# The last two batches' feed-forward by token tile, with the convolution taps folded into the weights

## What was changed

For batches 0 and 1 the feed-forward stays as it was. For batches 2 and 3 it works on one tile of 128 tokens at a time, with the tokens on the partitions and the 512 hidden channels along the free axis. The convolution is moved into the first product: the three taps are spread over the partitions (taps_spread), multiplied into the quantised weights (fold_taps) and split into a high and a low part (fold_high, fold_low). The quantised tokens are multiplied with three matrices, the identity and the identity shifted by one token either way, which gives the tokens transposed and shifted (near_transposed); they are split as well (tile_high, tile_low). Ten products of 512 columns for a tile (one of them adds the bias) then give its hidden values behind the convolution (tile_up). The row maximum is one reduction, and the rounded values are transposed for the second product. The attention chain of batch 3, which worked on both tiles in each call, is made of calls for one tile; first_sum is shown as the example. The order of the calls is new on all engines from the start on, and 11 warming products are left of 48. The buffers of the folded taps and of the shifted tokens lie in tensors whose first contents are no longer needed.

```diff
+        taps_raw = P[0][:, 0:6, :].rearrange("p a b -> p (a b)").rearrange("p (k f) -> p k f", k=3)
+        taps_hi, taps_lo = (G[:, 0:12, :].rearrange("p a b -> p (a b)").rearrange("p (k f) -> p k f", k=3) for G in (G_hi, G_lo))
+        near_hi, near_lo = ([G[:, 12:15, :].rearrange("p a b -> p (a b)"), vg[:, 0:3, :].rearrange("p a b -> p (a b)")]
+                            for G, vg in ((G_hi, wvg_hi), (G_lo, wvg_lo)))
+        bias_row = P[0][0:1, 12:14, :].rearrange("p a b -> p (a b)")
...
-            "P1": [("XT", 2)] + [("PAIR", n, k) for n in batches for k in range(1, HH, 2)] + [("H1", 2), ("H1", 3)],
-            "DEC": [("G", 0)] + [("UNIT", n, s) for n in batches for s in range(S)] + [(use, N - 1) for use in ("XQ",) + late_d],
-            "M": [("G", 1)] + [("UNIT", n, s) for n in batches for s in range(S)] + [("H3", 3)],
-            "Y": [("G", 2)] + [("Y", n) for n in batches] + [(use, N - 1) for use in late_c],
+                 + [("H", 2, 0), ("H", 3, 0)],
+            "P0": [("XT", 1)] + [("PAIR", n, k) for n in batches for k in range(0, HH, 2)] + [("TAPS", k) for k in (0, 2)] + [("H", 2, 1), ("H", 3, 1)],
+            "P1": [("XT", 2)] + [("PAIR", n, k) for n in batches for k in range(1, HH, 2)]
+                  + [("TAPS", k) for k in (1, 3)] + [("QT", d, t) for d in range(2, N) for t in range(NT)],
+            "DEC": [("G", 0)] + [("UNIT", n, s) for n in batches for s in range(S)] + [("WARM", 0)],
+            "M": [("G", 1)] + [("UNIT", n, s) for n in batches for s in range(S)]
+                 + [(use, last, 1) for use in late_c + ("XQ", "DOWN")],
+            "Y": [("G", 2)] + [("Y", n) for n in batches] + [(use, last, 0) for use in late_c + ("XQ", "DOWN")],
...
+            def shift_matrices():
+                pool.memset(shifts[:, :, :], 0.0).then_inc(pads_set, 1)
+                pool.wait_ge(pads_set, 1)
+                pool.wait_ge(early_loaded, 16)
+                pool.tensor_copy(shifts[:, 1, :], id_f).then_inc(pads_set, 1)
+                pool.tensor_copy(seqs(shifts[:, 0, :])[:, :, 1:L], seqs(id_f)[:, :, 0:L - 1]).then_inc(pads_set, 1)
+                pool.tensor_copy(seqs(shifts[:, 2, :])[:, :, 0:L - 1], seqs(id_f)[:, :, 1:L]).then_inc(pads_set, 1)
...
+            def fold_low(k):
+                pool.wait_ge(taps_high, k + 1)
+                pool.tensor_tensor(taps_lo[:, k, :], taps_raw[:, k, :], taps_hi[:, k, :].bitcast(F32), ALU.subtract).then_inc(taps_low, 1)
...
+            def fold_high(k):
+                bank = bank_of["TAPS", k]
+                act.wait_ge(bank.read, bank.number["TAPS", k])
+                for use in (("PAIR", 3, HH - 2), ("PAIR", 3, HH - 1)):
+                    bank_of[use].wait(act, use)
+                act.activation(taps_hi[:, k, :], taps_raw[:, k, :], ACT.Copy).then_inc(taps_high, 1)
+            def copy_bias_row():
+                bank = bank_of["TAPS", 3]
+                bank.wait(act, ("TAPS", 3))
+                act.wait_ge(pM.filled, pM.number["UNIT", 2, S - 1])
+                bank.done(act.activation(bias_row, bank.t[0:1, :], ACT.Copy))
...
+            def tile_high(f):
+                bank, t = bank_of["XQ", *f.key], f.tiles[0]
+                bank.wait(act, ("XQ", *f.key))
+                if f.n == 2:
+                    for use in (("PAIR", 3, HH - 2), ("PAIR", 3, HH - 1), ("GATE1", 3)):
+                        bank_of[use].wait(act, use)
+                else:
+                    before = bank_of["H", f.n - 1, t]
+                    before.wait(act, ("H", f.n - 1, t))
+                f.then(act.activation(near_tokens(f, 0), bank.t[:, 0:384], ACT.Copy), "xq_hi")
+            def tile_tanh(f):
+                bank, t = bank_of["H", *f.key], f.tiles[0]
+                bank.wait(act, ("H", *f.key))
+                f.then(act.activation(hidden(f), bank.t[:, :], ACT.Tanh, scale=0.5), "tanh")
+            def tile_integers(f):
+                bank, t = bank_of["QT", *f.key], f.tiles[0]
+                bank.wait(act, ("QT", *f.key))
+                down = DOWN_BEFORE[f]
+                down_bank = bank_of["DOWN", *down]
+                down_bank.wait(act, ("DOWN", *down))
+                bank.done(act.activation(qi[:, :, col(t)], bank.t[:, :].rearrange("p (c l) -> p c l", c=FB), ACT.Copy, bias=-MAGIC))
...
-            def first_sum(c):
-                bank = bank_of["ACC", c]
-                bank.wait(dve, ("ACC", c))
-                bank.done(dve.scalar_tensor_tensor(flat(r1[c % 2][:, :, :]), flat(x_s[:, mine(c), :]), 2.0, bank.t[:, 0:W], ALU.mult, ALU.add))
...
+            def first_sum(g):
+                bank = bank_of["ACC", *g.key]
+                bank.wait(dve, ("ACC", *g.key))
+                a, b = g.tiles[0], g.tiles[-1] + 1
+                bank.done(dve.scalar_tensor_tensor(flat(r1[g.i][:, a:b, :]), flat(x_s[:, NT * g.n + a:NT * g.n + b, :]), 2.0,
+                                                   bank.t[:, 0:128 * (b - a)], ALU.mult, ALU.add))
...
+            def fold_taps(k):
+                bank = bank_of["TAPS", k]
+                bank.wait(dve, ("TAPS", k))
+                dve.wait_ge(pM.filled, pM.number["UNIT", 2, S - 1])
+                bank.done(dve.tensor_tensor(taps_raw[:, k, :], bank.t[:, :], w1[:, :].bitcast(F32), ALU.mult))
+            def tile_low(f):
+                bank, t = bank_of["XQ", *f.key], f.tiles[0]
+                f.wait(dve, "xq_hi")
+                bank.done(dve.tensor_tensor(near_tokens(f, 1), bank.t[:, 0:384], near_tokens(f, 0).bitcast(F32), ALU.subtract))
+            def tile_silu(f):
+                bank = bank_of["H", *f.key]
+                f.wait(dve, "tanh")
+                bank.done(dve.scalar_tensor_tensor(hidden(f), hidden(f), 1.0, bank.t[:, :], ALU.add, ALU.mult))
+            def tile_largest(f):
+                bank, t = bank_of["H", *f.key], f.tiles[0]
+                dve.wait_ge(bank.read, bank.number["H", *f.key])
+                f.then(dve.tensor_reduce(um[f.i][:, t:t + 1], hidden(f), AX.X, ALU.max, apply_absolute_value=True), "um")
+            def tile_step(f):
+                t = f.tiles[0]
+                f.wait(dve, "um")
+                f.then(dve.tensor_scalar(ud[f.i][:, t:t + 1], um[f.i][:, t:t + 1], 2e-5, 1.0 / 127.0, ALU.max, ALU.mult), "ud")
+            def tile_step_inverse(f):
+                t = f.tiles[0]
+                f.wait(dve, "ud")
+                f.then(dve.reciprocal(us[f.i][:, t:t + 1], ud[f.i][:, t:t + 1]), "us")
+            def tile_output_scale(f):
+                t = f.tiles[0]
+                f.wait(dve, "ud")
+                f.then(dve.tensor_scalar(um[f.i][:, t:t + 1], ud[f.i][:, t:t + 1], half_w2[:, :], None, ALU.mult), "uscale")
+            def tile_round(f):
+                t = f.tiles[0]
+                f.wait(dve, "us")
+                f.then(dve.tensor_scalar(hidden(f), hidden(f), us[f.i][:, t:t + 1], MAGIC, ALU.mult, ALU.add), "rounded")
+            def tile_sum(f):
+                bank, t = bank_of["DOWN", *f.key], f.tiles[0]
+                f.wait(dve, "uscale")
+                bank.wait(dve, ("DOWN", *f.key))
+                dve.wait_ge(x3_ready.sem, x3_ready.at(f.n - 2)) if f.n - 2 < 2 else None
+                bank.done(dve.scalar_tensor_tensor(r3[f.i][:, t, :], bank.t[:, 0:128], um[f.i][:, t:t + 1], x2[f.i][:, t, :],
+                                                   ALU.mult, ALU.add))
+            def tile_stats(f):
+                bank, t = bank_of["DOWN", *f.key], f.tiles[0]
+                dve.wait_ge(bank.read, bank.number["DOWN", *f.key])
+                f.then(dve.bn_stats(st_d[f.i][:, t, :], r3[f.i][:, t, :]), "stats")
+            def tile_mean(f):
+                t = f.tiles[0]
+                f.wait(dve, "stats")
+                f.then(dve.bn_aggr(mv_d[f.i][:, t, :], st_d[f.i][:, t, :]), "mean")
+            def tile_apply(f):
+                t = f.tiles[0]
+                f.wait(dve, "rs")
+                f.then(dve.tensor_scalar(x_s[:, NT * f.n + t, :], r3[f.i][:, t, :], mv_d[f.i][:, t, 0:1], rs_d[f.i][:, t:t + 1],
+                                         ALU.subtract, ALU.mult), "stored")
...
+            def near_transposed(f):
+                bank = bank_of["XQ", *f.key]
+                quantised[f].wait(pe, "xq")
+                pe.wait_ge(pads_set, 4)
+                bank.turn(pe, ("XQ", *f.key))
+                bank.fill(pe.matmul(bank.t[:, 0:384], xq[f.i][:, f.tiles[0], :], flat(shifts[:, :, :]), start=True, stop=True))
+            def taps_spread(k):
+                bank = bank_of["TAPS", k]
+                pe.wait_ge(w1_ready, 1)
+                bank.turn(pe, ("TAPS", k))
+                for c in range(FB):
+                    src = fcw[:, c, k:k + 1] if k < 3 else fcb[:, c:c + 1]
+                    last = pe.transpose(bank.t[:, col(c)], src.broadcast_to([128, 128]), id_f)
+                bank.fill(last)
+            def tile_up(f):
```

(169 more changed lines are left out.)

1129 lines of the change are left out of this document (509 added, 620 removed).

## The program it belongs to

```python
def _layernorm(x, g, b): ...            # mean and variance of the last axis
def attn(x): ...                        # gated state-space layer, a memory, + residual
def xattn(Q, K, V, pad_mask):           # Q @ Wq + bq, masked softmax, out @ Wo + bo, layernorm
    ...

def act_quant(x):
    scale = 127.0 / jnp.clip(jnp.max(jnp.abs(x), axis=-1, keepdims=True), 1e-05)
    return jnp.clip(jnp.round(x * scale), -128, 127) / scale

def weight_quant(w):
    scale = 1.0 / jnp.clip(jnp.mean(jnp.abs(w)), 1e-05)
    return jnp.clip(jnp.round(w * scale), -1, 1) / scale

def bit_linear(x, w):
    return jnp.einsum('bsd,hd->bsh', act_quant(x), weight_quant(w))

def ffn(x, w1, conv_w, conv_b, w2):     # x 128 wide, hidden 512 wide
    h = bit_linear(x, w1)
    h = depthwise_conv1d(h, conv_w, conv_b)     # three taps along the sequence of 64 tokens
    return bit_linear(h * sigmoid(h), w2)

x = _layernorm(x + attn(x))
x = _layernorm(x + xattn(x, ctx_1024, ctx_1024, mask))
x = _layernorm(x + ffn(x, w1, conv_w, conv_b, w2))
```

## Where the time went without the edit

| | before |
| --- | --- |
| time, median of 3 runs | 163.8 us (163.75 to 165.35) |
| span of the profiled execution, slowest core | 161.8 us |
| spans of the 8 cores | 157.5 to 161.8 us |
| TensorE busy | 136.3 us, 84% |
| VectorE busy | 107.0 us, 66% |
| ScalarE busy | 97.3 us, 60% |
| GpSimd busy | 55.4 us, 34% |
| chain that ended last, share by engine | PE 62%, DVE 17%, DMA 7%, ACT 5% |

### Profiler output for the unedited kernel

The page is one execution under the profiler, slowest core; times in us unless marked ns, Lnnn a source line. Parts: engine busy times, 40 slices in busy tenths (PEclk is TensorE's granted clock), DMA queues, the critical chain, the costliest instruction groups (busy, mean ns, idle before and its releaser), DMA issues.

```text
span 161.8 us, 3580 instructions; the slowest of 8 cores (157.5 to 161.8 us)
## 1 busy us (share of the span) xinstructions
PE 136.3 (84%) x1284; PEld 95.7 (59%) x1284; DVE 107.0 (66%) x346; ACT 97.3 (60%) x251; POOL 55.4 (34%) x100
## 2 busy tenths in 40 slices
PE   7653799999999999799999999999876966956730
PEld 2152799976666978577788567665653534333410
DVE  0101507356338636179669899999859999999991
ACT  4306589279691765764788969633795424698502
POOL 2434420184200059422027306421624243607122
PEclk9977698579999999999999999999999998696995
DMA  5999950000000000000000000000000000000001
GB/s 111 204 215 315 344 246 4 0 2 0 4 0 6 0 0 4 2 0 4 0 0 4 0 4 2 6 0 0 4 0 0 0 0 6 0 0 2 32 32 65
DMA packets 2565, 6.55 MB, mean 40 GB/s; under 512 B 290, under 2 KB 1442, under 8 KB 2420
## 3 DMA queue, kind: packets, MB, share of 16 engines
q1 hardware_dynamic: 2548, 6.33, 13.5%
HBM read 5.81 MB, written 0.52 MB: 39 GB/s over the span
## 4 chain that ended last, share of the span: by engine, by line
PE 62%; DVE 17%; DMA 7%; ACT 5%; SPq 3%; issue 3%; POOL 1%; POOLq 0%; DVEq 0%
PE pM L1673 10%; DMA P<-in_wb 7%; PE pP L1557 5%; PE pP L1558 5%; PE pP L1559 5%; PE pDEC L1663 3%; DVE fa L1163 3%; PE pDEC L1661 3%; PE pY L1699 2%; PE pC L1539 2%; PE pA L1686 2%; SPq L342 2%; ACT ew L686 2%; PE pC L1626 2%; SPq L350 1%
## 5 line engine op out<-in xcount | busy, mean ns | idle before, releaser
L612 ACT ACTIVATE P<-pP 128x512 f32<-128x512 f32 x32 | 18.7, 596 | 10.5 <-PE pP L1559 10.3
L1539 PE MATMUL pC<-warm_src 128*128 128x512 bf16 x60 | 20.6, 491 | 1.7 <-DVE warm_src L927 1.0
L1557 PE MATMUL pP<-xn_hi,G_hi 128*128 128x256 f32 x64 | 20.8, 325 | 0.0
L1558 PE MATMUL pP<-xn_lo,G_hi 128*128 128x256 f32 x64 | 18.5, 289 | 0.0
L1559 PE MATMUL pP<-xn_hi,G_lo 128*128 128x256 f32 x64 | 18.5, 289 | 0.0
L1673 PE MATMUL pM<-P,xnT 128*64 128x512 f32 x64 | 17.2, 615 | 0.0
L1007 DVE SCALAR_TENSOR_TENSOR conv<-pA,early_s,conv 128x252 f32<-128x252 f32 (+2 forms) x24 | 11.3, 473 | 6.8 <-ACT conv L630 6.2
L437 POOL TENSOR_SCALAR vT<-vT 128x256 f32<-128x256 f32 x8 | 3.3, 411 | 33.4 <-ACT vT L640 33.4
L621 ACT ACTIVATE Lm<-pDEC 128x512 f32<-128x512 f32 x16 | 9.6, 599 | 7.7 <-PE pDEC L1663 4.3
L1026 DVE TENSOR_TENSOR ML<-pM,Lm 128x512 f32<-128x512 f32 x16 | 11.0, 687 | 4.5 <-PE pM L1673 3.1
L1557 PEld LDWEIGHTS pP<-xn_hi,G_hi 128*128 128x128 f32 x64 | 12.9, 202 | 1.3 <-issue 1.1
(11 more groups left out here) (282 smaller groups left out, 372.2 us busy)
## 6 DMA issues: line engine op xcount, KB each, us to landing
later_s<-in_later SPq DMA_DIRECT2D x1, 1417.5 KB, 14.2
P<-in_wc SPq DMA_DIRECT2D x2, 512.0 KB, 8.1
P<-in_wb SPq DMA_DIRECT2D x2, 512.0 KB, 9.5
bf_s<-in_bf SPq DMA_DIRECT2D x1, 544.0 KB, 12.4
x_s<-in_x SPq DMA_DIRECT2D x4, 128.0 KB, 9.4
ctxT<-in_ctx_t SPq DMA_DIRECT2D x1, 512.0 KB, 14.7
out_x<-x_s SPq DMA_DIRECT2D x4, 128.0 KB, 1.9
wvg<-in_w_vg SPq DMA_DIRECT2D x1, 256.0 KB, 8.3
```

Source lines behind the costliest of these rows:

```text
L612: last = act.activation(P[n % 2][:, 2 * k:2 * k + 2, :], bank.t[:, :].rearrange("p (h l) -> p h l", h=2), ACT.Copy)
L1539: pe.matmul(bank.t[:, :], warm_src[:, 0:1].broadcast_to([128, 128]), warm_src[:, 0:1].broadcast_to([128, 512]), start=True, stop=True)
L1557: pe.matmul(dst, w_hi, x_hi, start=True, stop=False)
L1558: pe.matmul(dst, w_hi, x_lo, start=False, stop=False)
```

## On the chip

The edit cost 2.6% of the run time.

The changed kernel takes 168.37 us (median of 4 runs, 167.42 to 168.51) and the kernel before 163.78 us (median of 4). The ratio is 1.0258, with a 95% interval of 1.0202 to 1.0315, so the change makes the kernel 2.6% slower. The slowest core's span is 166.2 us in the profiled execution.

A forecast was written before the change was run, and what follows sets the result against it. VectorE was taken to bound the end from about 121 us; 2.5 us won behind batch 3's tokens and one from the call order gave 163.8 - 3.5 = 160.3 us, range 156.5 to 164.3.

The forecast's parts named there:

- The work taken from VectorE: Both batches' feed-forward: about 19 us of VectorE operations removed, about 14 us of 512-wide ones added, so VectorE gains 5 us.
- The chain of waits before: From about 121 us nearly all VectorE, busy 9.69 of 10 us from 140 to 150, TensorE only 6.60.
- The stretch behind batch 3's quantised tokens: From 141.75 us to the last apply: 14.7 us instead of 17.2, so 2.5 us won.
- The stretch ahead of these tokens: Before 141.75 us: about 2 of VectorE's 5 us gain, used up by folds, two subtractions and batch 3's attention split.
- TensorE's products: End of the kernel: 40 products of 512 columns take 10 to 12 us, which fits beside VectorE.
- The clock: Clock falls to its lower level, products take some 18 us, kernel ends at 166 us; chance of over 1% slower 0.12.
- The new call order: First 120 us, where TensorE is nearly full: may win one more us.

## Review

### Why the prediction was wrong

The prediction was 160.3 us, a gain of 3.5; measured were 168.37 us, a loss of 4.6. The tail in what follows is the stretch from the start of TensorE's last score product, at about 109 us, to the start of the last apply, as the median of the cores; it is cut in two where batch 3's quantised tokens get ready. Point by point:

- **The work taken from VectorE, 19 us against 14 added, a gain of 5.** By the durations of the instructions both were sized rightly: 19.1 us are gone and 13.7 came. But VectorE's busy time rose from 107.0 to 108.9 us. First, its other operations grew by 4.2 us, among them the first scaling of the tokens by 1.9 and the third apply by 1.1. Second, a sum of durations counts overlaps twice. A tap lasts 0.47 us, but in the kernel before the operation behind it starts 0.39 us after it:

```profile
146.07 0.47 DVE L1163 SCALAR_TENSOR_TENSOR fa<-pA,later_s,fa 128x252 f32<-128x252 f32 x1
146.46 0.46 DVE L1163 SCALAR_TENSOR_TENSOR fa<-pM,later_s,fa 128x252 f32<-128x252 f32 x1
```

All durations of VectorE (each kernel's slowest core) add to 126.5 us before and 125.3 after, so the overlap shrank from 19.5 to 16.4 us, another 3.1. That makes 1.9 us more (-5.4 + 4.2 + 3.1) instead of 5 less.
- **The chain of waits before, read as nearly all VectorE from about 121 us.** That is too simple: 3.72 us of it, from 147.74 on, are eleven warming products on TensorE that a transpose stands behind. VectorE was busy for 4.93 of 5 us meanwhile, so nothing else hangs on it.
- **The stretch behind batch 3's quantised tokens, 2.5 us shorter.** This was right: 18.4 us before, 15.5 after, with VectorE busy for 14.0 us instead of 16.6.
- **The stretch ahead of these tokens, taken as unchanged, as the folds of the taps into the weights, two subtractions and the split of batch 3's attention by tile use up what is removed.** This step failed, and with it the whole gain. (The folds and subtractions were in the 14 us already, so the forecast even charged them twice.) VectorE is busy for 29.4 us there instead of 26.5, which takes back the 2.6 us won behind. With GpSimd's subtractions for the low parts cut it was 28.0, so 1.4 of the 2.9 us are VectorE slowed by GpSimd beside it. The tokens come 5.9 us later after the last score product, as VectorE waits more too: TensorE runs its calls in order, and the first tile's shift, bias and nine products stand ahead of batch 1's second product, whose result VectorE needs before it can normalise batch 3; VectorE stood still for 2.0 us. With that order changed the tokens came 2.15 us earlier, but the tail was only 0.45 us shorter.
- **TensorE's products, 10 to 12 us that fit beside VectorE.** This step failed too, and it made the loss. The chain runs on TensorE almost without a gap from 135.5 to 157 us, and in the 20 us from 135 to 155 TensorE is busy for 19.3 to 19.8 us in every core, where it was 10.2 to 14.4 before. Of the 40 products 36 have about the forecast speed at the upper clock (0.23 us for 512 columns). The four that add the bias are plain fp32 and take 1.05 us each, 4.6 times as long, and the fp32 shifts of 384 columns, 0.65 us each, weren't counted at all. At the upper clock that is 36 x 0.23 + 4 x 1.05 + 4 x 0.65 = 15.1 us instead of 10 to 12; even so it did fit beside VectorE at that clock. At the lower clock, in which the first tile's ten products ran, it didn't.
- **The clock, named as the strongest way to a slower kernel, at 18 us for the products and 166 us in all.** It fell, but only up to the end of the first tile's products: with most warming products between the attention products of batch 3 gone, TensorE is busy for 2.74 of 5 us there, the granted clock falls to 0.50, and a product of the first tile takes 0.43 us. With the taps' transposes in the stretch ahead it was priced at 5.7 us over the forecast; measured for the clock are 2.65 us. The 166 us were too low all the same, because the gain that they start from wasn't there.
- **The new call order, 1 us won in front.** Nothing was won: the last score product comes about 1 us later, and with the old order put back in front the kernel took 168.33 us. What makes this part is open.

**The main cause** of the loss is TensorE's clock: in the changed kernel TensorE, and not VectorE, sets the tail, because it runs the first part of it at the lower clock. The cause of the missing gain is that VectorE's work in the tail didn't shrink. Both are read from this table (us; the cores at the upper clock are those that held 1.00 over the stretch in question):

| | tail | VectorE busy | VectorE idle | TensorE busy |
| --- | --- | --- | --- | --- |
| before | 47.55 | 43.1 | 4.6 | 32.3 |
| after | 50.55 | 43.4 | 7.2 | 41.8 |
| 15 warming products back, three cores at the upper clock | 47.9 | 43.4 | 4.5 | 40.9 |
| the same and no bias products, two cores at the upper clock | 47.65 | 43.3 | 4.4 | 37.0 |

The tail is 3.0 us longer. With 15 warming products put back it is 47.9 us in each of the three cores that held the upper clock, so 2.65 of the 3.0 us go with the clock. With the bias products left out and nothing else changed, it is 1.7 us shorter. Two changes that helped VectorE alone, GpSimd's subtractions cut (1.5 us off two groups) and the small results put ahead of the first tile's products (batch 3's tokens 2.15 us earlier), moved the tail by only about 0.5 us each, as TensorE binds it at the lower clock. At the upper clock VectorE is as busy and as idle as before, and taking 3.9 us of work from TensorE shortens the tail by 0.25 us only; so the tail is back where it was, with nothing won. About 1 us of the loss lies ahead of the tail, and its cause isn't shown.

### What to carry to other kernels

When work moves from the engine that binds a stretch to one that seems half free, count it by the data type and the clock that it will have, and lay it out in time. Here 15.1 us of new products fitted beside VectorE at the upper clock (a tail of 47.9 us, 47.55 before) and didn't where the clock had fallen (50.55). What the relieved engine gains is counted by its busy time in the stretch that ends the kernel, not by a sum of durations over all of it: 5 us less by that sum were 0.3 us more in the tail. Warming products may be dropped only once the real products fill their gaps, and here these gaps lay just ahead of the new products. An engine that runs its calls in order turns a long call into a wait for every short one behind it, so short results that another engine waits for go first; but this pays only while the engine itself isn't what binds.

### What the runs showed of the hardware

- At the upper clock a product with one row of contraction and 512 columns in plain fp32 took 1.05 us (two instructions in the trace), and an fp32r product of the same 512 columns with 128 rows took 0.23 us. The Trainium skill ("FP8 and Floating Point Precision", section "TensorE Precision Notes") says that true fp32 makes four passes through the array; the trace roughly agrees, with 4.6 times. One row instead of 128 saved nothing: the fp32 product of 384 columns and 128 rows took 0.65 us, which is less for each column.
- While GpSimd subtracted two 512-wide tensors (2.50 us), VectorE's fp32 operations from SBUF took 1.69 us for two instead of 0.71, and a step on two columns took 0.68 instead of 0.17. The Trainium skill ("GPSIMD Engine Reference", section "1. Specifications") says that GpSimd's SBUF interfaces are shared with VectorE and that they contend with its two-port and two-input instructions. The trace shows the contention, on instructions with one tensor input; in which mode they ran it doesn't show.
- With the same code, cores of one execution differed in the clock: with 15 more warming products some held 1.00 throughout and others fell for a part of the stretch, with tails of 47.9 to 50.2 us. Three cores at 1.00 gave the same tail to 0.1 us, while the time of the slowest core scattered from 164.66 to 168.04 us.
